# Transposes of gathered rows and sums over d moved among the matmul pairs of a three-layer CIN tower

**Trace summary.** The page is one execution under the profiler, slowest core; times in us unless marked ns, Lnnn a source line. Parts: engine busy times, 40 slices in busy tenths (PEclk is TensorE's granted clock), DMA queues, the critical chain, the costliest instruction groups (busy, mean ns, idle before and its releaser), DMA issues. The chain is left out here.

```text
span 654.7 us, 9141 instructions
## 1 busy us (share of the span) xinstructions
PE 607.0 (93%) x3172; PEld 248.6 (38%) x3172; DVE 574.0 (88%) x338; ACT 355.3 (54%) x665; POOL 444.0 (68%) x305
## 2 busy tenths in 40 slices
PE   4398999979999999989999999999999999999988
PEld 3252332225443433334443433334343433334434
DVE  4759999968989898997989898998989898999863
ACT  0172755519375573729465582829375573829251
POOL 6787778878878694988878696877876260806120
PEclk9589999989999999999999999999999999999989
DMA  6899989996896879497795879498896879391000
GB/s 175 181 234 250 220 233 215 273 194 173 183 249 144 194 211 228 156 216 218 167 265 124 187 218 210 176 215 228 179 259 130 204 200 231 134 216 30 2 1 1
DMA packets 60175, 119.82 MB, mean 183 GB/s; under 512 B 15271, under 2 KB 33734, under 8 KB 60054
## 3 DMA queue, kind: packets, MB, share of 16 engines
q1 hardware_dynamic: 41798, 111.02, 68.3%
q10 hardware_dynamic: 10768, 6.53, 3.9%
q0 software_dynamic: 7584, 1.96, 3.1%
HBM read 115.27 MB, written 5.25 MB: 184 GB/s over the span
## 5 line engine op out<-in xcount | busy, mean ns | idle before, releaser
L487 DVE TENSOR_TENSOR z_dve<-xq,x0b 128x2048 f32<-128x2048 f32 x211 | 468.8, 2282 | 56.7 <-ACT xq L641 22.5
L883 PE MATMUL acc<-z_dve,w_cin 128*64 128x512 f32 x1688 | 390.4, 601 | 13.7 <-DVE z_dve L487 13.5
L442 POOL TENSOR_TENSOR z_pool<-x0b,xs 128x2048 f32<-128x2048 f32 x45 | 204.6, 4561 | 109.6 <-ACT xs L641 108.6
L426 POOL DMA_INDIRECT emb<-in_tbl_dram,ids_all x224 | 219.7, 981 | 71.9 <-issue 69.8
L883 PEld LDWEIGHTS acc<-z_dve,w_cin 128*64 128x64 f32 x1688 | 123.7, 138 | 239.2 <-issue 180.0
L649 ACT ACTIVATE xq<-acc 32x512 f32<-32x512 f32 x256 | 144.4, 564 | 3.4
L641 ACT ACTIVATE xq<-acc 64x512 f32<-64x512 f32 x128 | 73.0, 570 | 111.1 <-DVE z_dve L487 61.9
L883 PE MATMUL acc<-z_pool,w_cin 128*64 128x512 f32 x360 | 84.9, 592 | 0.0
L641 ACT ACTIVATE xs<-acc 64x512 f32<-64x512 f32 x124 | 73.3, 591 | 1.9
L487 DVE TENSOR_TENSOR z_dve<-xq,x_rot 128x2048 f32<-128x2048 f32 x30 | 67.2, 2279 | 0.0
L883 PE MATMUL acc<-z_dve,w_sym 128*64 128x512 f32 x256 | 59.0, 600 | 1.0 <-DVE z_dve L487 1.0
(11 more groups left out here) (97 smaller groups left out, 235.3 us busy)
## 6 DMA issues: line engine op xcount, KB each, us to landing
x0b<-x0t SPq DMA_DIRECT2D x120, 512.0 KB, 10.7
x_rot<-x0t SPq DMA_DIRECT2D x60, 512.0 KB, 6.6
x_rep<-x0t SPq DMA_DIRECT2D x15, 512.0 KB, 5.1
x0b<-x0t SPq DMA_DIRECT2D x16, 256.0 KB, 8.4
emb<-in_tbl_dram,ids_all POOLq DMA_INDIRECT x224
x0t<-emb_t ACTq DMA_DIRECT2D x28, 128.0 KB
w_cin<-in_L_rec_W_dram SPq DMA_DIRECT2D x16, 64.0 KB, 2.7
x_lo<-x0t SPq DMA_DIRECT2D x15, 64.0 KB
```

The source lines that it names most:

```text
L426: nc.gpsimd.indirect_dma_start(out=rows[:, D * f:D * f + D], out_offset=None, in_=tables[f], in_offset=bass.IndirectOffsetOnAxis(ap=ids_al ...
L442: nc.gpsimd.tensor_tensor(z_pool[:, n % ZP_SLOTS, :, :], x0b[b % 2][:, 2 * j:2 * j + 2, :], xs[l - 1][:, :].unsqueeze(1).broadcast_to([P, ...
L487: nc.vector.tensor_tensor(z_dve[:, base % Z_SLOTS, :, :], in0.unsqueeze(1).broadcast_to([P, 2, N]), in1, ALU.mult).then_inc(z_made, 1)
L883: ins = nc.tensor.matmul(acc[l][K * side:K * side + K, :], weights[c], z[:, c, NH * side:NH * side + NH], start=start and c == 0, stop=sto ...
```

**Timings so far.**

| What | Value |
|---|---|
| time, median of 3 runs | 654.18 us |
| time of the profiled execution | 656.51 us |
| its span | 654.7 us |
| TensorE matmuls busy | 607.0 us, 93% |
| VectorE busy | 574.0 us, 88% |
| GpSimd busy | 444.0 us, 68% |
| ScalarE busy | 355.3 us, 54% |
| L487 product on VectorE, mean of one | 2282 ns (x211) |
| L883 matmul of a pair, count | x1688 (`z_dve`, `w_cin`) |
| L649 spread of a quarter on ScalarE, mean of one | 564 ns (x256) |
| L736 copy of transposed rows on ScalarE, mean of one | 369 ns (x14) |
| middle tile, 352.8 to 426.1 us: TensorE, VectorE, ScalarE, GpSimd busy | 71.57, 68.07, 43.60, 58.43 us |

**Task.**

```python
e = jnp.stack([tbl_f[ids[:, f]] for f in range(32)], axis=1)      # [1024, 32, 16]
x0 = xk = e
outs = []
for W in (W0, W1, W2):                                            # [32, 32 or 64, 64]
    xk = relu(einsum('bmd,bhd,mhk->bkd', x0, xk, W))
    outs.append(sum(xk, axis=2))
h = concatenate(outs + [dense_ctx], axis=1)                       # [1024, 208]
h = relu(h @ W_top1 + b_top1)
h = relu(h @ W_top2 + b_top2)
y = h @ W_top3                                                    # [1024, 1]
```

**Change tried.** On TensorE the transposes of half 1 of tile t+1 move from behind the seventh pair of layer 1 (k = 0) to behind layer 0; the sums over d move from ahead of layer 2 (k = 0) to behind its fourth pair; the transposes of half 0 of tile t+2 move from behind the third to behind the fifth pair of layer 2 (k = 1). On ScalarE the copy and the DRAM writes of half 1 move from ahead of layer 1's spreads to behind the three of them. The first tile's other transposes stay.

```diff
@@ ScalarE, body(t) @@
                     if k == 0 and first_tile:
                         move_half(1, 0)
-                    elif k == 0 and not last_tile:
-                        move_half(t + 1, 1)
                     x2_nat(t, k)
                     x2_pool(t, k)
                     x2_swp(t, k)
+                    if k == 0 and not first_tile and not last_tile:
+                        move_half(t + 1, 1)
                     if not last:
                         x1_pool(t, k + 1)
@@ TensorE, body(t) @@
                         if k == 0 and i == 2 and first_tile:
                             transpose_half(1, 0)
-                        if k == 0 and i == 6 and not first_tile and not last_tile:
-                            transpose_half(t + 1, 1)
                     if not is_last(t, k):
                         layer0(t, k + 1)
                     if not first_tile:
-                        if k == 0:
-                            if not last_tile:
-                                pe.wait_ge(emb_copied, 2 * (t + 1))
-                            sum_d(t - 1)
-                        else:
+                        if k == 0 and not last_tile:
+                            transpose_half(t + 1, 1)
+                        if k == 1:
                             mlp2(t - 1)
                     claim(2, t, k)
                     for i, (v, j) in enumerate(l2_order(blk(t, k))):
@@
                             pe.wait_ge(emb_copied, 1)
                             transpose_half(1, 1)
-                        if i == 2 and k == 1 and more:
+                        if i == 3 and k == 0 and not first_tile:
+                            if not last_tile:
+                                pe.wait_ge(emb_copied, 2 * (t + 1))
+                            sum_d(t - 1)
+                        if i == 4 and k == 1 and more:
                             if first_tile:
                                 pe.wait_ge(emb_copied, 2)
                             else:
```

**Effect.** New time over old: 1.0065, so slower.

The kernel after the change takes 659.24 us (median of 26 runs, 654.82 to 665.79) against 654.8 us for the one before (median of 26 runs, 651.33 to 658.67): ratio 1.0065, 95% interval 1.0043 to 1.0086. That is 0.65% slower, clear of noise. The profiled execution took 663.73 us, with a span of 661.9 us. The ratios in this document leave out runs that lie over 1.5% above the fastest run of the same kernel; where that sets the median and the ratio apart, both are given.

What follows compares the result with a forecast made beforehand. TensorE was taken to set a middle tile's pace (73.3 us), with a chain setting the fourth pair's start. Costs of +8.4 us and gains of -3.4 and -5.8 gave -0.8, so 653.5 us, between 649.5 and 659.

Steps and rivals of the forecast that it cites:

- The later table: Tile t+1's table reaches DRAM 7 us later, behind ScalarE's spread; named as a risk, with nothing in the sum.
- the gains: The forecast's savings on TensorE: 5.8 us of waits for gathered rows, 3.4 at the second half, 0.37 in six tiles.
- The sums' cost: First half, sums over d behind layer 2's fourth pair: 24 matmuls, 1.5 us; net +1.15 in six tiles, +1.5 in the last.
- its slower case: Later ScalarE copy and writes delay the next swapped spread 3 us; if 1.3 us show in each of six tiles, 661.5 us.
- The wait for the bias and relu: Second half, transposes before layer 2's fourth pair wait 1.02 us for ScalarE; moving them gives -0.7 us in five tiles, -3.4.
- the other transposes: Half 1's transposes on TensorE, no longer ahead of the end of layer 1: 0.37 us gained per tile.
- The waits for gathered rows: TensorE's transposes waited 3.94 and 1.85 us for gathered rows; some 6 us later they find them: -5.8 us.

**Why the prediction missed: a chain that would not shrink, and a table that came late.**

The forecast was 653.5 us (649.5 to 659), a hair faster; 659.24 were measured, slower by 0.65%. Two steps failed. The later table (the next tile's rows, which ScalarE now writes to DRAM later) stood in the sum with nothing and cost 3.75 us, by way of the extra, GpSimd's small product for layer 0. And the gains stood there with 11.4 us, where 6.0 to 7.5 came. Besides, the sums were charged 0.24 us too little in each tile.

**Main cause.** The sums over d lay in a stretch that TensorE has to fill anyway. Behind the end of layer 1 ScalarE spreads the accumulator natural, for GpSimd and swapped, VectorE makes one product, and only then can the fourth pair of layer 2 start. The stretch from layer 0's first pair to that pair is 12.11 us before the change and 12.12 after it, so moving the sums out of it gained nothing, and behind the fourth pair they cost their full length. With the sums alone moved the kernel took 666.49 us against 655.25, 1.65% more (1.43 to 1.86), and a tile 1.75 us more.

**The sums' cost: the right mechanism, a size too small.** The forecast saw this and charged 1.5 us for each set of 24 matmuls, by the row of the first sixteen. Measured are 1.74 us. By the starts, sixteen that alternate between the lower and the upper half of the output partitions take 0.87 us, and the last eight, which all write partitions 0 to 63, take 0.87 us as well: 109 ns each against 54. The Trainium skill, "TensorEngine Tiling (Array Packing)", Key Properties, states that tiles of the array operate independently; the trace agrees, with its 54 against 109 ns. Over seven tiles the error is 1.7 us. (Two slips of arithmetic in the forecast change nothing: 1.5 less 0.37 is 1.13 and not 1.15, and its slower case adds up to 661.3 and not 661.5.)

**The later table: named as the way to be slower, with a chance too small and by another path.** The forecast had ScalarE's copy and writes behind the spreads delay the next swapped spread, and put VectorE's slack against it. That spread did end 3.8 us later in the tile, where the forecast had 3, and VectorE idled 2.83 us before its next products, but TensorE ran layer 1 without a gap. The loss came by GpSimd, on which the forecast put nothing. Its extra of layer 0 waits for the operands that are loaded from the late table, 25.7 us in seven waits where it had been 1.8 in one; behind it stand fourteen gathers of 1.25 us, and behind them the product for the fifth pair of layer 2. The slack there is small: before the change, in the tile in which GpSimd stops once for 8.0 us between two gathers, the product ended at 271.30 and TensorE took it at 271.59. After it, TensorE waited 2.94 and 2.54 us in two tiles, the first again the one with the stop of 8.0 us, and ran at a slow clock behind each, so that these tiles took 4.66 and 4.17 us more than their neighbours. With nothing changed but the extra behind seven of the gathers, the changed kernel took 655.49 us instead of 659.24; the same edit on the kernel before made no difference that can be told from none (ratio 0.998, 0.9954 to 1.0006, so up to 3.0 us could be its own). With only the sums moved and the table in its old place GpSimd waited 0.2 us for these operands. Not every execution seems to pay this in full: the changed kernel's runs spread over 11 us, and with the later extra over under 4.

**The wait for the bias and relu: held.** The forecast expected 0.7 us less in five tiles. The fourth pair comes 1.03 us earlier at the second half, and the transposes give 0.5 us of it back later, 0.52 net by the starts. The 0.37 us that the forecast took for the other transposes held too: with only these, their copy and their writes moved a tile took 72.82 us instead of 73.32, 0.50 less.

**The waits for gathered rows: gone, as said.** In the profile before they were 3.94 and 1.85 us; in the one after there is none. With the slow clock behind the longer one, the first result row was copied out at 204.2 us before and at 197.1 after. Other executions had less to gain: the same waits were 2.58 us in one profile with the transposes at their old place, and 2.26 and 1.36 in another. Taking 5.8 us from one execution, itself 656.51 us and above its median, was too much.

**The sum.** With the transposes moved, the sums at their old place and GpSimd's extra later, the kernel took 647.28 us. That is 7.5 us under the kernel before, and 6.0 under the kernel before with the same later extra (653.32): the gains, of which the forecast had 11.4 (5.8, 3.4, and 0.37 in each of six tiles). In its profile one tile still waited 2.14 us for GpSimd and took 3.9 us more; how the rest divides between smaller waits for gathered rows and other things was not measured. Moving the sums behind the fourth pair then cost 8.2 us (655.49), and the late operands 3.75 (659.24). These are differences of medians; by the ratios to the kernel before they are 6.6 and 4.7. The sums cost less here than the 10.8 us that they cost alone. Some 3.2 us of that is seen in the profiles: the tile in which GpSimd stops for 8.0 us lost 0.68 us with the sums behind the fourth pair and 3.87 with them in their old place. A likely reason is that a shorter tile misses GpSimd's product more easily; in the kernel with the sums back and nothing else undone, whose fastest run took 646.88 us, the profile has three such waits and the median is 655.42. Against the forecast's -0.8 us the kernel lost 4.4. By this order of steps the difference is the gains, 3.9 us short of 11.4, plus the late operands, 3.75, less 2.3 by which the sums' 8.2 us stayed under the 10.5 charged for them: they cost more in each undisturbed tile, and gave part of it back at GpSimd.

**What to carry to other kernels.**

Before moving small work on the engine that sets the pace, look for the stretch whose length another engine's chain sets: work is free inside it up to its idle time, and costs its full length one step behind it. When a copy or a DRAM write moves, follow the data and not the engine: find who loads it, what the loader collides with, and what an in-order engine does behind the operation that waits. A change with one gain and one loss is best split on the chip. Here the transposes' half of it ran in 646.88 us at best and in 655.42 in the median, no faster than before. With GpSimd's extra put later as well it was worth 1.1%, and the whole was 0.65% slower.

**What the runs showed of the hardware.**

- TensorE's clock. After an idle time of 3.94 us the granted clock was 0.50 (1.2 GHz) from 142 to 148, and it fell too after 4.02, 2.94, 2.58, 2.54 and 2.14 us. After 3.20, 2.26, 2.19 and 1.85 us the matmuls ran at full pace (granted clock 1.00, 2.4 GHz). All eight profiles have the same pause of 2.91 us in the last tile: behind it the clock fell to 0.50 in five of them and stayed at 1.00 in three. The length of a pause alone does not decide. The Trainium skill, "TensorE: Matmul & The Clock Gate", Part 1, names the same two levels; the trace agrees.
- What a DMA takes depends on what is on its way already. Before the change the writes of a middle tile were issued while the DMA engines were full (share 1.04 from 367 to 371), and the loads that wait for them began 6.8 us later; after it they met a share of 0.25 (375 to 377), and the loads began 2.8 us later. Over all writes of a profile the median time to landing was 5.3 us before and 2.2 after. So writes issued 11.3 us later in the tile moved the loads behind them by only 7.2. But those stood close ahead of the next large load: `x_hi`, 64 KB, issued at 456.86 and followed 1.3 us later by 4 MB of `x0b`, was there only at 472.
- GpSimd stopped once for 7.9 to 8.1 us between two gathers, in the kernel before and in every other profile here. No run shows why.
